# Expert widths in steps of 8, one branch around an empty loop, and down products block by block

## The edit

The widths of the ranks go to steps of 8 columns (the note with the change gives the sum before as 4336). Each of the five engines tests `nov > 0` once and goes around the loop when there is no overflow tile. The down products run over all chunks of one block before the next block, where they ran over all blocks of one chunk; each block signals at its own last matmul. In the last shared window the transposes of the first expert's rows move with it.

```diff
-    SIZES = (320, 304, 304, 304, 288, 272, 272, 272, 256, 256, 256, 256, 240, 240, 240, 224)
+    SIZES = (312, 304, 304, 296, 280, 272, 272, 264, 248, 240, 240, 240, 240, 232, 224, 216)
...
             nov = pool.value_load(ntile[0:1, 0:1], min_val=0, max_val=MAXOV)
-            with pool.Fori(0, MAXOV) as t:
-                with pool.If(t < nov):
-                    pool.wait_ge(s_slot, t + (ROUTED + 1))
...
-                pool.end_ifs()
+            with pool.If(nov > 0):
+                with pool.Fori(0, MAXOV) as t:
+                    with pool.If(t < nov):
+                        pool.wait_ge(s_slot, t + (ROUTED + 1))
...
+                    pool.end_ifs()
+            pool.end_ifs()
...
-                for kk in range(KD):
-                    if kk % 4 == 0:
-                        converted(w, 4 + kk // 4)
-                    pe.wait_ge(s_hlo, unit0[w] + (kk // 2 + 1 if per == 1 else kk + 1))
-                    for b, (b0, m) in enumerate(blocks[w]):
+                for b, (b0, m) in enumerate(blocks[w]):
+                    for kk in range(KD):
+                        if b == 0 and kk % 4 == 0:
+                            converted(w, 4 + kk // 4)
+                        if b == 0:
+                            pe.wait_ge(s_hlo, unit0[w] + (kk // 2 + 1 if per == 1 else kk + 1))
                         last = down_k(bank[4 + b], par, kk, b0, m, n)
-                        if kk == KD - 1:
-                            last.then_inc(s_down, 1)
-                    if w + 1 == NSW and kk in (3, 5, 7) and (kk - 3) // 2 < len(blocks[NSW]):
-                        rows_T(NSW, (kk - 3) // 2)
+                        if w + 1 == NSW and b == 1 and kk in (1, 3, 5) and kk // 2 < len(blocks[NSW]):
+                            rows_T(NSW, kk // 2)
+                    last.then_inc(s_down, 1)
```

More of the change, by code:

```diff
@@ L503, in _ @@
             nov = sp.value_load(ntile[0:1, 0:1], min_val=0, max_val=MAXOV)
[L504 to L512, removed]
+            with sp.If(nov > 0):
+                with sp.Fori(0, MAXOV) as t:
+                    with sp.If(t < nov):
+                        rk = sp.value_load(tab[0:1, bass.ds(t, 1)], min_val=0, max_val=E0 - 1)
+                        e = sp.value_load(ordi[0:1, bass.ds(rk, 1)], min_val=0, max_val=E0 - 1)
+                        sp.wait_ge(s_vend, t + 1)
+                        sp.dma_start(xs[:, 0, :].bitcast(I32), xs_dram[bass.ds(t * P + OVB, P), :]).then_inc(s_xsl[0], 16)
+                        for c in range(NPC):
+                            load_chunk(vst[:, c, :], s_vw, e, c)
+                    sp.end_ifs()
+            sp.end_ifs()
             for m in range(E1 + 1):
@@ L613, in _ @@
             nov = pool.value_load(ntile[0:1, 0:1], min_val=0, max_val=MAXOV)
-            with pool.Fori(0, MAXOV) as t:
-                with pool.If(t < nov):
-                    pool.wait_ge(s_slot, t + (ROUTED + 1))
[L617 to L622, removed]
-                pool.end_ifs()
+            with pool.If(nov > 0):
+                with pool.Fori(0, MAXOV) as t:
+                    with pool.If(t < nov):
+                        pool.wait_ge(s_slot, t + (ROUTED + 1))
+                        pool.wait_ge(s_osb, t + (ROUTED + 1))
+                        pool.sem_inc(s_adding, 1)
+                        pool.indirect_dma_start(acc_dram, bass.IndirectOffsetOnAxis(slot[:, 0, 0:1], 0), osb[:, 0, :], None,
+                                                compute_op=ALU.add).then_inc(s_ost, 16)
+                        pool.wait_ge(s_ost, t * 16 + (16 * ROUTED + 16))
+                        pool.sem_inc(s_vend, 1)
+                    pool.end_ifs()
+            pool.end_ifs()
             link(pool.memset(mhalf[:, :], -0.5))
@@ L840, in _ @@
             nov = act.value_load(ntile[0:1, 0:1], min_val=0, max_val=MAXOV)
[L841 to L859, removed]
@@ new lines, in _ @@
+            with act.If(nov > 0):
+                with act.Fori(0, MAXOV) as t:
+                    with act.If(t < nov):
+                        act.wait_ge(s_vend, t + 1)
+                        act.wait_ge(s_vw, t * 160 + 160)
+                        for c in range(NPC):
+                            act.activation(wbuf[:, 1, 0, c * CH:(c + 1) * CH], vst[:, c, :], ACT.Copy, scale=WSCALE)\
+                                .then_inc(s_hi, 1)
+                        act.wait_ge(s_xtr, t + (BLOCKS + 1))
+                        act.copy(xT(0, P), bank[7][:, :].bitcast(F16).rearrange("p (k n) -> p k n", n=P)).then_inc(s_xTs, 1)
+                        for q in range(4):
+                            act.wait_ge(s_gu, t * 8 + (2 * UNITS + 2 * q + 1))
+                            if q >= 2:
+                                act.wait_ge(s_h, t * 4 + (UNITS + q - 1))
+                            act.activation(sil[:, q % 2, 0:2 * P], bank[2 * (q % 2)][:, 0:2 * P], ACT.Silu,
+                                           scale=1.0 / WSCALE).then_inc(s_sil, 1)
+                            act.wait_ge(s_h, t * 4 + (UNITS + q + 1))
+                            act.copy(hT(P)[:, 2 * q:2 * q + 2, 0, :],
+                                     hbuf[:, q % 2, 0:2 * P].rearrange("p (k n) -> p k n", k=2)).then_inc(s_hhi, 1)
+                    act.end_ifs()
@@ L1338, in _ @@
             nov = dve.value_load(ntile[0:1, 0:1], min_val=0, max_val=MAXOV)
[L1339 to L1364, removed]
@@ new lines, in _ @@
+            with dve.If(nov > 0):
+                with dve.Fori(0, MAXOV) as t:
+                    with dve.If(t < nov):
+                        rk = dve.value_load(tab[0:1, bass.ds(t, 1)], min_val=0, max_val=E0 - 1)
+                        dve.wait_ge(s_xsl[0], t * 16 + (LOADS0 + 16))
+                        dve.tensor_scalar(pw[:, 0, 0:1], ext(0)[:, bass.ds(rk, 1)], 1.0, None, ALU.mult)
+                        dve.tensor_scalar(slot[:, 0, 0:1], ext(0)[:, E0:E0 + 1], 1.0, None, ALU.mult).then_inc(s_slot, 1)
+                        for c in range(NPC):
+                            dve.wait_ge(s_hi, t * NPC + (PIECES + c + 1))
+                            dve.scalar_tensor_tensor(out=wbuf[:, 1, 1, c * CH:(c + 1) * CH], in0=vst[:, c, :],
+                                                     scalar=WSCALE, in1=wbuf[:, 1, 0, c * CH:(c + 1) * CH],
+                                                     op0=ALU.mult, op1=ALU.subtract).then_inc(s_lo, 1)
+                        for q in range(4):
+                            dve.wait_ge(s_gu, t * 8 + (2 * UNITS + 2 * q + 2))
+                            dve.wait_ge(s_sil, t * 4 + (UNITS + q + 1))
+                            dve.scalar_tensor_tensor(out=hbuf[:, q % 2, 0:2 * P], in0=bank[2 * (q % 2) + 1][:, 0:2 * P],
+                                                     scalar=1.0 / WSCALE, in1=sil[:, q % 2, 0:2 * P],
+                                                     op0=ALU.mult, op1=ALU.mult).then_inc(s_h, 1)
+                            dve.wait_ge(s_hhi, t * 4 + (UNITS + q + 1))
+                            at = hT(P)[:, 2 * q:2 * q + 2]
+                            dve.tensor_tensor(at[:, :, 1, :], hbuf[:, q % 2, 0:2 * P].rearrange("p (k n) -> p k n", k=2),
+                                              at[:, :, 0, :], ALU.subtract).then_inc(s_hlo, 1)
+                        dve.wait_ge(s_down, t + (BLOCKS + 1))
+                        dve.wait_ge(s_slot, t + (ROUTED + 1))
+                        dve.tensor_scalar(osb[:, 0, :], bank[4][:, :], pw[:, 0, 0:1], 1.0 / WSCALE, ALU.mult, ALU.mult)\
+                            .then_inc(s_osb, 1)
+                    dve.end_ifs()
@@ L1909, in _ @@
             nov = pe.value_load(ntile[0:1, 0:1], min_val=0, max_val=MAXOV)
[L1910 to L1931, removed]
@@ new lines, in _ @@
+            with pe.If(nov > 0):
+                with pe.Fori(0, MAXOV) as t:
+                    with pe.If(t < nov):
+                        pe.wait_ge(s_xsl[0], t * 16 + (LOADS0 + 16))
+                        for j in range(2 * CC):
+                            last = pe.transpose(bank[7][:, j * (P // 2):(j + 1) * (P // 2)].bitcast(F16),
+                                                xs[:, 0, j * P:(j + 1) * P], ident16[:, :])
+                        last.then_inc(s_xtr, 1)
+                        pe.wait_ge(s_xTs, t + (BLOCKS + 1))
+                        for q in range(4):
+                            pe.wait_ge(s_lo, t * NPC + (PIECES + q + 1))
+                            if q >= 2:
+                                pe.wait_ge(s_sil, t * 4 + (UNITS + q - 1))
+                            gate_up(bank[2 * (q % 2)], 0, 1, 0, (2 * q, 2 * q + 1), P).then_inc(s_gu, 1)
+                            if q >= 2:
+                                pe.wait_ge(s_h, t * 4 + (UNITS + q - 1))
+                            gate_up(bank[2 * (q % 2) + 1], 0, 1, 1, (2 * q, 2 * q + 1), P).then_inc(s_gu, 1)
+                        pe.wait_ge(s_lo, t * NPC + (PIECES + NPC))
+                        for kk in range(KD):
```

(4 more changed lines are left out.)

## The program it belongs to

```python
x = _rmsnorm(hidden_states, ln_weight).reshape(-1, H)
probs = jax.nn.softmax(x @ router_weight, axis=-1)
top_vals, top_idx = jax.lax.top_k(probs, 4)
aff = jnp.zeros((T, E), x.dtype).at[jnp.arange(T)[:, None], top_idx].set(top_vals)
gu = jnp.einsum('th,ehi->eti', x, gate_up_proj)      # i = 2 * 1024
gate, up = jnp.split(gu, 2, axis=-1)
h = jax.nn.silu(gate) * up
expert_out = jnp.einsum('eti,eih->eth', h, down_proj)
routed = jnp.einsum('te,eth->th', aff, expert_out)
sh = jax.nn.silu(x @ shared_gate_w) * (x @ shared_up_w)
return (routed + sh @ shared_down_w).reshape(B, S, H)
```

## Baseline

| | |
|---|---|
| median of 3 | 1158.22 us |
| profiled execution, its own time | 1159.06 us |
| its span in the trace | 1157.2 us |
| PE busy | 930.2 us (80%) |
| DVE busy | 667.9 us (58%) |
| ACT busy | 509.6 us (44%) |
| chain that ended last | PE 51%, DVE 17%, issue 8%, DMA 7%, POOL 6%, ACT 6% |

### Its profile

How to read it: one execution, slowest core, us unless ns; L and a number is a source line. 1 busy time by engine, 2 the same in 40 slices (tenths; PEclk the granted TensorE clock), 3 DMA queues, 4 the chain that set the end, 5 groups by cost and what they waited for, 6 DMA issues and landing times.

```text
span 1157.2 us, 16845 instructions
## 1 busy us (share of the span) xinstructions
PE 930.2 (80%) x6135; PEld 613.5 (53%) x6135; DVE 667.9 (58%) x1278; ACT 509.6 (44%) x649; POOL 196.6 (17%) x199
## 2 busy tenths in 40 slices
PE   6854899999999999999999999999993032815653
PEld 4321587776655655665675777788881021701211
DVE  5342746825645555555645666556650587776973
ACT  3411241125534533534543545554530599334651
POOL 2000001173010110110011010011111000347554
PEclk8986989999999999999999999999997555655665
DMA  9992000656666466466566767677651355014118
GB/s 338 317 369 97 0 2 1 211 206 234 206 191 207 129 188 204 129 186 211 160 181 186 236 221 217 209 244 220 213 181 18 128 191 203 1 50 168 37 63 192
DMA packets 136786, 195.18 MB, mean 169 GB/s; under 512 B 10017, under 2 KB 85921, under 8 KB 136450
## 3 DMA queue, kind: packets, MB, share of 16 engines
q1 hardware_dynamic: 124544, 163.48, 42.4%
q0 software_dynamic: 11184, 30.33, 10.7%
q10 hardware_dynamic: 978, 0.30, 0.1%
HBM read 145.88 MB, written 48.20 MB: 168 GB/s over the span
## 4 chain that ended last, share of the span: by engine, by line
PE 51%; DVE 17%; issue 8%; DMA 7%; POOL 6%; ACT 6%; another core or an unknown queue 3%; DVEq 1%; SPq 1%; POOLq 0%; ACTq 0%
PE ps L1835 25%; PE ps L1845 18%; DMA xbs<-xs_rows 3%; POOL xs_rows L599 3%; DVE wbuf L1253 2%; ACT wbuf L796 2%; DMA area<-n_L_ffn_shared_up_w_dram 2%; PE ps L1757 2%; PE ps L1825 1%; POOL xg_rows L661 1%; PE ps L1731 1%; DMA area<-og_rows,back 1%; DVE hbuf L1233 1%; POOL area L685 1%
## 5 line engine op out<-in xcount | busy, mean ns | idle before, releaser
L1835 PE MATMUL ps<-area,wbuf 128*128 128x256 f16 (+6 forms) x3840 | 448.1, 278 | 1.8 <-ACT area L786 1.8
L1835 PEld LDWEIGHTS ps<-area,wbuf 128*128 128x128 f16 x3840 | 374.4, 98 | 67.7 <-issue 3.4
L1253 DVE SCALAR_TENSOR_TENSOR wbuf<-area,wbuf 128x2048 f16<-128x2048 f32 x96 | 217.2, 2290 | 109.6 <-ACT wbuf L796 109.6
L1845 PE MATMUL ps<-wbuf,area 128*128 128x512 f16 (+6 forms) x1152 | 265.0, 380 | 0.0
L1845 PEld LDWEIGHTS ps<-wbuf,area 128*128 128x128 f16 (+6 forms) x1152 | 105.0, 100 | 151.0 <-issue 49.1
L796 ACT ACTIVATE wbuf<-area 128x2048 f16<-128x2048 f32 x96 | 179.9, 1905 | 0.0
L608 POOL DMA_INDIRECT acc_rows<-xbs,slot x40 | 60.8, 1521 | 553.6 <-DVE xbs L1280 429.3
L767 ACT ACTIVATE sil<-ps 128x512 f32<-128x512 f32 (+6 forms) x112 | 53.7, 480 | 168.5 <-PE ps L1835 168.5
L1233 DVE SCALAR_TENSOR_TENSOR hbuf<-ps,sil 128x512 f32<-128x512 f32 (+6 forms) x112 | 61.6, 550 | 88.2 <-PE ps L1835 88.1
L774 ACT CAST area<-hbuf 128x512 f16<-128x512 f32 (+2 forms) x48 | 29.1, 607 | 124.4 <-DVE hbuf L1233 124.4
L777 ACT CAST area<-hbuf 128x304 f16<-128x304 f32 (+3 forms) x64 | 27.8, 435 | 98.8 <-DVE hbuf L1233 98.8
(11 more groups left out here) (341 smaller groups left out, 923.8 us busy)
## 6 DMA issues: line engine op xcount, KB each, us to landing
area<-_L_ffn_gate_up_proj_dram SPq DMA_DIRECT2D x128, 512.0 KB, 4.5
area<-in_L_ffn_down_proj_dram SPq DMA_DIRECT2D x32, 1024.0 KB, 6.8
xs_rows<-area SPq DMA_DIRECT2D x1, 17457.0 KB, 52.4
area<-in_L_ffn_Wg_dram SPq DMA_DIRECT2D x8, 1024.0 KB, 5.7
xbs<-xs_rows SPq DMA_DIRECT2D x28, 264.5 KB, 7.9
area<-in_L_ffn_Wd_dram SPq DMA_DIRECT2D x8, 512.0 KB, 6.5
acc_rows<-rtb POOLq DMA_DIRECT2D x1, 2304.0 KB, 15.5
wbuf<-in_x_dram SPq DMA_DIRECT2D x4, 512.0 KB, 6.2
```

The lines of the kernel that those rows point to most:

```text
L1253: dve.scalar_tensor_tensor(out=wbuf[:, at, 1, c * CH:(c + 1) * CH], in0=stage[:, n % NSTG, :], scalar=WSCALE, in1=wbuf[:, at, 0, c * CH:(c ...
L1835: last = pe.matmul(to[:, j * n:(j + 1) * n], wbuf[:, par, wh, n0:n0 + P], xT(at, n)[:, xh * CC + k, :], start=first, stop=(k == CC - 1 and ...
L1845: last = pe.matmul(to[0:m, :], hT(n)[:, kk, hh, b0:b0 + m], wbuf[:, par, wh, n0:n0 + C], start=(kk == 0 and hh == 0 and wh == 0), stop=(kk ...
```

## Expected

The prediction took TensorE to bound the sixteen expert windows, with every engine running the empty overflow loop behind them. Widths 7, block order 13 and end 15.4 us sum to 35 us, so 1123 us, range 1116 to 1131.

## Measured

The edit saved 2.9% of the run time.

The changed kernel takes 1124.62 us (median, 1123.44 to 1125.49) against 1157.98 us in the same series: ratio 0.9714, 95% interval 0.9695 to 0.9732, so about 33 us faster. The forecast was 1123 us.

What follows compares the result with a forecast made beforehand.

Steps and rivals of the forecast that it cites:

- The end: Behind the last expert: without the empty loop and with block 0 added early, the read starts near 886, not 901.41: 15.4 us.
- The block order: Down products of eight three-block windows: block by block, two weight-load width changes stay of 16, saving 13 us.
- The widths: Gate/up: 120 columns fewer, 9.6 us; about 2.5 us lost to the row wait in two-block windows, 7 us kept.
- No price for the last hidden chunk: Down products: block 0 wants the chunk about 4 us after gate/up, not 8; there by about 3.5, so no stall.
- The other side: Overflow loop: tighter widths fail to hold some expert's tokens, it does real work, time about 1190 us; chance of slower 0.05.

## Afterwards

### Why the prediction was right, and which of its terms were off

The forecast was 35 us less than 1158, made of 13 us from the block order, 7 us from the widths and 15.4 us from the end without the loop. About 33 us were measured. The main cause of the gain is where it was put: an empty loop that held back a read, and a change of weight-load width inside the innermost loop. Of the 34.1 us between the two traces 17.1 lie at the end, between the last eviction and the accumulator's first use, and the down stages of the three-block windows got 11.7 us shorter. But the closeness of the sum owes something to misses that cancel: the windows of three blocks gained less than forecast, and the stretch ahead of the experts, for which there was no term, came out 3.5 us shorter.

**The end, half of the gain: right, 15.4 forecast, 17.1 measured.** Before, every engine ran 32 empty turns behind its last real work; on VectorE they began at the last eviction (878.7 us), and the accumulator was first used 29.3 us later. The read stands in the sync queue behind a weight load that waits until VectorE has left the loop. GpSimd had the landing of the last add at 888.7 us, ScalarE's turns ended at 887.5 us and VectorE's at 900.3 us; the read went out at 901.4 us, 12.7 us after the landing. With the change the accumulator is used after 12.2 us. With the branch alone it is 16.6 us and the kernel takes 12 us less; with the block order alone it is 29.2 us. So 12.7 us belong to the branch, and the other 4.4 us to both together: block 0's add goes out under block 1's matmuls, but that is worth nothing while a loop stands behind it. The times fit that, the three parts alone (12.0, 10.3 and 6.0 us) summing to 28 and together making 33, but with intervals of 4.5, 3.4 and 2.5 us to either side they do not show it by themselves. Two sizes inside the term were wrong and partly cancel. From the last add's issue to the read it took 8.3 us, not 5.7, in the changed kernel, where the next layer's weight load starts 0.5 us ahead of it; with the branch alone the first add has those loads beside it and takes 9.5 us, the second 4.3. And the read delivered after 2.7 us, not 6.6: before, a weight load had been issued 1.0 us ahead of it. That these loads are the cause is read from their position in three traces and not shown; no run moved them.

**The block order: the mechanism right, 13 forecast, 11.7 measured in the down stages, and part given back.** The reading was that a change between a 128-wide and a narrow weight load costs 0.11 us, and that 16 changes a window become 2. The 13 us hold a slip: 1.7 us for 16 changes, 14 of them saved in eight windows, are 12 us, and 11.7 us came. The eight down stages went from 17.2 to 15.75 us each. Tripling the changes in the kernel before (48 a window, same products) took the stage to 20.7 us and the kernel to 1184.4 us: the same 0.108 us a change, while the stages of two blocks, of 96 to 128 tokens each, stayed at 10.36 us. Taking two full blocks in turn and only the narrow one apart kept 15.76 us. The Trainium skill, page "TensorEngine Tiling (Array Packing)", section Key Properties, has a rule that fits: "Changing tiling mode (not just tile) drains the TensorE". The traces agree with it as far as they go: a change to or from blocks of 8 to 64 leaves the gap, one between 128 and 88 to 120 does not. Which tiling mode a narrow load runs in, no run here shows.

**What the order gave back: missed.** The forecast took 15.6 us from three-block windows (13 and 2.6), or 14.6 us without the slip; they gained 9.9. The step that was missing is a wait in the first expert's window. In the last shared window the transposes of the first expert's rows moved together with the order, and the expert windows began 1.8 us sooner after that window's down products (11.7 us for 13.5). But the rows of the second expert came hardly sooner: their load was issued 3.9 us earlier and arrived 1.2 us earlier, with the DMA engines full (356 GB/s from 280 to 290 us). TensorE waited 4.1 us for 1.4, and the granted clock was 0.83 in the 10 us that hold the wait (1.2 GHz for 3.4 us of it, 2.4 GHz ahead of them and behind), so the next 48 matmuls took 7.6 for 6.5 us. Together this is about 4 us of the missing 4.7. With two full blocks in turn again and these transposes back at their old place, in the changed kernel, that window waited 1.5 us, its clock stayed at 1.00, and it took 44.2 us for 48.2. Where the kernel starts its expert windows (3.5 us earlier in the trace) the forecast had no term; 1.8 us of it is this same move.

**The widths: 7 kept of 9.6 forecast, 6.0 measured alone.** 120 columns fewer are 9.6 us of gate/up products, 32 of them in three-block windows and 88 in two-block windows. That part of the gain in the two-block windows would go into the wait for token rows was the right step, and in the change its size was near: 4.5 us forecast, 4.2 kept. That owes something to the other edits. With the widths alone the waits for rows rose from 4.6 to 9.3 us, and of the 7.0 us of matmuls taken from two-block windows 2.9 came out. The 120 columns are right, as the list before sums to 4304 and not to 4336. The wait was read from a wait of 0.3 us before one transpose: the load of rows was released by VectorE's splitting behind the previous window's gate/up, and landed just when TensorE came. When the row loads were issued two weight chunks earlier in the changed kernel, all 9.8 us of waiting went, and the kernel's ratio fell from 0.971 to 0.961 (1110.7 us).

**No price for the last hidden chunk: right for this change, by the luck of the other wait.** Block 0's down products now run over all eight chunks of the hidden width before any other block's, so they want the last chunk sooner after ScalarE and VectorE have made it; the forecast put that at nothing. TensorE waited 0.2 us for it. With the rows loaded earlier the same wait is 2.6 us: about 4 us behind gate/up is too soon once nothing else holds TensorE.

**The other side** was an overflow tile, at 5%. It did not happen: 40 adds before and after. Its price, some 50 us for a tile's work, was not measured.

### What to carry to other kernels

Look at the weight loads of a matmul loop by shape: where a narrow stationary block stands between full ones, an "issue" gap appears at each change, and sorting the loop by shape pays it once. An empty run-time loop costs where its end releases something, here a read of DRAM, so test once around it and ask what else then becomes visible (the first block's early add was worth 4.4 us only without the loop). Before counting a saved column as time, look for a wait of a few tenths in the same window: a load that lands just in time becomes the limit with the next saving, and then moving its issue earlier can be worth more than the columns (here about 9 us in the expert windows, where the columns alone gave 6).

### What the runs showed of the hardware

- One change between a 128-wide weight load and one of 64 or fewer columns costs TensorE 0.10 to 0.11 us at granted clock 1.00, seen at 2, 16 and 48 changes a stage (0.101 us with 16 columns, 0.108 with 48, 0.112 with 64). In the traces it shows as an idle of 0.42 us of the weight loads with the releaser "issue".
- An empty turn of the run-time loop took VectorE 0.66 us (32 turns, 21 us), in register moves and two compare-and-branch instructions that the profile does not count as busy.
- Toward or just after the end of waits of TensorE of 2.2, 3.3 and 4.1 us in full work the granted clock fell to 0.5 (1.2 GHz), for 3.4, 6.8 and 3.4 us; behind waits of 1.3 to 1.8 us it stayed at 1.00 (2.4 GHz). Behind the wait of 4.1 us 48 matmuls of 312 columns took 7.63 and then 6.52 us, behind that of 3.3 us 48 of 320 columns took 9.12 and then 6.68.
- Matmuls of 216 to 320 columns kept one price, 0.08 us a column over 192 matmuls, although a weight load of 98 ns on average stands before each: at 216 columns a matmul took 92.5 ns.
